# DLRM tower with a compressed interaction network: one more split first-layer chunk, in two buffers, with other places for lookups and for the casts of the tail

## The diff under test

Split chunks become 1, 2, 4 and 5 and use two buffers in turn (`pair_hi` and `pair_lo` as before, and the third slots of `cur_hi` and `cur_lo`). The high and low part of a group's first split chunk are made while the group two ahead of it on ScalarE's count is at its last tile, before GpSimd makes the last chunk's pairs. The split of the first-layer weights comes one group sooner on GpSimd; lookups go to other chunks. The places of the first-layer chunks among the banks move. In each bank the product with `lo` goes last, and the wait for `lo_made` goes down to it. In the tail ScalarE makes two of the four float32 `h1` chunks.

```diff
 SPLIT_FROM = 4
-SPLIT = (1, 3, 5)
-SPLIT_HI_AT = {(0, 0): 0, (1, 0): 1, (2, 3): 2}
-SPLIT_LO_AT = {0: 0, 1: 1, 3: 2}
+SPLIT = (1, 2, 4, 5)
+SPLIT_SLOTS = 2
+SPLIT_HI_AT = {(0, 2): 1, (1, 3): 2, (2, 0): 3}
+SPLIT_LO_AT = {0: (1,), 2: (2,), 3: (3,)}
+FIRST_SPLIT_HI_AT = (3, 0)
+FIRST_SPLIT_LO_AT = NC1 - 1
+LOOKUPS_BEHIND = (2, 0, 0, 2, 3, 0, 3)
+AFTER_SPLIT = 4
...
-LAYER1_AT = {(0, 6): 0, (0, 9): 1, (1, 6): 2, (2, 3): 3, (2, 8): 4, (3, 1): 5, (3, 4): 6}
+LAYER1_AT = {(0, 4): 0, (0, 8): 1, (1, 4): 2, (1, 9): 3, (2, 4): 4, (2, 9): 5, (3, 4): 6}
 E_TURN_AT = (0, 2)
 FIRST_LAYER1_AT = {(2, 6): 0, (2, 8): 1, (3, 0): 2, (3, 2): 3, (3, 3): 4, (3, 5): 5, (3, 6): 6}
 FIRST_E_TURN_AT = (2, 4)
...
 SPLIT_Z3_AT = PLAIN + 8
 SPLIT_TOP2_AT = (PLAIN + 12, PLAIN + 16)
+H1_BY_VECTOR = 2
 WARM = 16
 W2_CHUNKS = [slice(f * M, min(F, f + SPLIT_FIELDS) * M) for f in range(PLAIN, F, SPLIT_FIELDS)]
...
         prod = sb("prod", [P, 2, M, SLICES])
         acc = sb("acc", [P, ACC, M])
+        pair_his = (pair_hi[0:KC, :], cur_hi[0:KC, 2, :])
+        pair_los = (pair_lo[0:KC, :], cur_lo[0:KC, 2, :])
         cur2 = sb("cur2", [P, CUR2, M])
         gram = sb("gram", [P, FG, B])
         z1 = sb("z1", [P, B])
...
         top1_done = sem("top1_done")
         h1_hi_made = sem("h1_hi_made")
         h1_made = sem("h1_made")
+        h1_by_scalar = sem("h1_by_scalar")
         h1_lo_made = sem("h1_lo_made")
         top2_done = sem("top2_done")
         h2_made = sem("h2_made")
...
         def splits(group, k):
             return (group - SPLIT_FROM) * len(SPLIT) + k + 1
+        def slot_of(group, k):
+            return (splits(group, k) - 1) % SPLIT_SLOTS
         def ws_of(c):
             return ws[0:KC, c * M:(c + 1) * M]
...
             def split_pairs(group, k):
                 pool.wait_ge(pair_hi_made, splits(group, k))
-                nc.gpsimd.tensor_tensor(pair_lo[0:KC, :], rows[0:KC, 2 + SPLIT[k], :],
-                                        pair_hi[0:KC, :].bitcast(F32), ALU.subtract).then_inc(pair_lo_made, 1)
+                slot = slot_of(group, k)
+                nc.gpsimd.tensor_tensor(pair_los[slot], rows[0:KC, 2 + SPLIT[k], :],
+                                        pair_his[slot].bitcast(F32), ALU.subtract).then_inc(pair_lo_made, 1)
             make_indices(slice(0, 1), NG)
             pool.wait_ge(idx_made, 1)
...
                 gather(2, q)
             for i in range(NG - 1):
                 ahead = list(range(LQ)) if 0 < i < NG - 2 else []
-                if i == SPLIT_FROM:
+                if i == SPLIT_FROM - 1:
+                    ahead = ahead[:LQ - AFTER_SPLIT]
+                if i == SPLIT_FROM - 1:
                     split_ws()
                 for c in range(NC1):
-                    if i >= SPLIT_FROM and c in SPLIT_LO_AT:
-                        split_pairs(i, SPLIT_LO_AT[c])
+                    if i >= SPLIT_FROM:
+                        for k in SPLIT_LO_AT.get(c, ()):
+                            split_pairs(i, k)
+                    if i + 1 >= SPLIT_FROM and c == FIRST_SPLIT_LO_AT:
+                        split_pairs(i + 1, 0)
+                    if i == SPLIT_FROM and c == 0:
+                        for q in range(LQ - AFTER_SPLIT, LQ):
+                            gather(i + 1, q)
                     make_pairs(i + 1, c)
-                    for q in ahead[:2]:
+                    now = 2 if i < SPLIT_FROM else LOOKUPS_BEHIND[c]
+                    for q in ahead[:now]:
                         gather(i + 2, q)
-                    ahead = ahead[2:]
-            for k in range(len(SPLIT)):
+                    ahead = ahead[now:]
+                assert not ahead
+            for k in range(1, len(SPLIT)):
                 split_pairs(NG - 1, k)
             pool.wait_ge(layer1_chunks, layer1_through(NG - 1, NC1 - 1))
             nc.gpsimd.memset(dense, 0.0).then_inc(dense_zero, 1)
...
             def split_pairs(group, k):
                 c = SPLIT[k]
                 wait_pairs(act, group, c)
-                if k > 0:
-                    act.wait_ge(layer1_chunks, layer1_through(group, SPLIT[k - 1]))
+                if k >= SPLIT_SLOTS:
+                    act.wait_ge(layer1_chunks, layer1_through(group, SPLIT[k - SPLIT_SLOTS]))
                 elif group > SPLIT_FROM:
-                    act.wait_ge(layer1_chunks, layer1_through(group - 1, SPLIT[-1]))
-                nc.scalar.copy(pair_hi[0:KC, :], rows[0:KC, 2 + c, :]).then_inc(pair_hi_made, 1)
+                    act.wait_ge(layer1_chunks, layer1_through(group - 1, SPLIT[k - SPLIT_SLOTS]))
+                nc.scalar.copy(pair_his[slot_of(group, k)], rows[0:KC, 2 + c, :]).then_inc(pair_hi_made, 1)
             def copy_first_e(h):
                 act.wait_ge(e_turned, h + 1)
...
                     last.then_inc(act_products, 1)
                     if SPLIT_FROM <= i + 1 < NG and (q, r) in SPLIT_HI_AT:
                         split_pairs(i + 1, SPLIT_HI_AT[q, r])
+                    if SPLIT_FROM <= i + 2 < NG and (q, r) == FIRST_SPLIT_HI_AT:
+                        split_pairs(i + 2, 0)
                     if i == NG - 1 and (q, r) == DENSE_AT:
                         act.wait_ge(dense_in, 16 * 6)
                         nc.scalar.copy(pair_hi[:, :], dense).then_inc(dense_hi_made, 1)
...
                 act.wait_ge(top1_done, c + 1)
                 nc.scalar.activation(h1_hi[:, c, :], ring(TAIL + c)[:, :], ACT.Relu,
                                      bias=bt1[:, c:c + 1]).then_inc(h1_hi_made, 1)
+            for c in range(H1_BY_VECTOR, H1 // P):
+                nc.scalar.activation(h1[:, c, :], ring(TAIL + c)[:, :], ACT.Relu,
+                                     bias=bt1[:, c:c + 1]).then_inc(h1_by_scalar, 1)
             act.wait_ge(top2_done, 1)
             nc.scalar.activation(h2[:, 0, :], et[:, :], ACT.Relu, bias=bt2[:, 0:1]).then_inc(h2_made, 1)
             for h in range(2):
...
             dve.wait_ge(weights_in, 16 * 4)
             for c in range(H1 // P):
                 dve.wait_ge(h1_hi_made, c + 1)
-                nc.vector.tensor_scalar(h1[:, c, :], ring(TAIL + c)[:, :], bt1[:, c:c + 1], 0.0, ALU.add,
-                                        ALU.max).then_inc(h1_made, 1)
-                dve.wait_ge(h1_made, c + 1)
+                if c < H1_BY_VECTOR:
+                    nc.vector.tensor_scalar(h1[:, c, :], ring(TAIL + c)[:, :], bt1[:, c:c + 1], 0.0, ALU.add,
+                                            ALU.max).then_inc(h1_made, 1)
+                    dve.wait_ge(h1_made, c + 1)
+                else:
+                    dve.wait_ge(h1_by_scalar, c - H1_BY_VECTOR + 1)
                 nc.vector.tensor_tensor(h1_lo[:, c, :], h1[:, c, :], h1_hi[:, c, :].bitcast(F32),
                                         ALU.subtract).then_inc(h1_lo_made, 1)
...
                     pe.wait_ge(ws_lo_made, k + 1)
                 pe.wait_ge(pair_lo_made, splits(group, k))
                 w_hi, w_lo = split_ws_of(ws_hi, k), split_ws_of(ws_lo, k)
-                hi, lo = pair_hi[0:KC, :], pair_lo[0:KC, :]
+                hi, lo = pair_his[slot_of(group, k)], pair_los[slot_of(group, k)]
                 nc.tensor.matmul(l1[:, :], w_lo, hi, start=first, stop=False)
                 nc.tensor.matmul(l1[:, :], w_hi, lo, start=False, stop=False)
                 nc.tensor.matmul(l1[:, :], w_hi, hi, start=False, stop=last).then_inc(layer1_chunks, 1)
...
             pe.wait_ge(block_ones, 2 * GT)
             for n in range(NT):
                 i, q = divmod(n, GT)
-                if n == 0:
-                    pe.wait_ge(lo_made, 1)
-                if n == FIRST_T or n >= GT and q == 0:
-                    pe.wait_ge(lo_made, of_group(i))
+                half_through = 1 if n == 0 else of_group(i) if n == FIRST_T or n >= GT and q == 0 else 0
+                wait(pe, hi_made, half_through)
                 hi = cur_hi[:, i % 2, q * P:(q + 1) * P]
                 lo = cur_lo[:, i % 2, q * P:(q + 1) * P]
                 for b in range(NB):
...
                     cols = slice(b * BANK, b * BANK + len(fields(b)) * M)
                     out = ring(k)[:, 0:len(fields(b)) * M]
                     nc.tensor.matmul(out, hi, w1_lo[:, cols], start=True, stop=False)
-                    nc.tensor.matmul(out, lo, w1_hi[:, cols], start=False, stop=False)
-                    nc.tensor.matmul(out, hi, w1_hi[:, cols], start=False, stop=True).then_inc(layer2_bank, 1)
+                    nc.tensor.matmul(out, hi, w1_hi[:, cols], start=False, stop=False)
+                    if b == 0:
+                        wait(pe, lo_made, half_through)
+                    nc.tensor.matmul(out, lo, w1_hi[:, cols], start=False, stop=True).then_inc(layer2_bank, 1)
                     for group, batch in batches_after(i, q, b):
                         make_grams(group * BATCHES + batch)
                     if i == 0 and (q, b) == SECOND_HALF_E_TURN_AT:
```

## The computation

```python
e = jnp.stack([tbl_f[ids[:, f]] for f in range(39)], axis=1)
x0 = xk = e
for W in (f0, f1, f2):                        # (39*39,128), (128*39,128), (128*39,128)
    z = jnp.einsum('bfd,bgd->bfgd', x0, xk).reshape(b, f * g, d)
    xk = jnp.einsum('bpd,pm->bmd', z, W)
    outs.append(xk)
z = jnp.sum(jnp.concatenate(outs, axis=1), axis=-1)
h = jnp.maximum(jnp.concatenate([z, dense_ctx], axis=1) @ W_top1 + b_top1, 0.0)
h = jnp.maximum(h @ W_top2 + b_top2, 0.0)
y = h @ W_top3
```

## Baseline

| of the profiled execution | |
|---|---|
| its own time / span | 629.38 us / 627.5 us |
| TensorE busy | 603.0 us, 96% |
| VectorE busy | 562.9 us, 90% |
| ScalarE busy | 530.5 us, 85% |
| GpSimd busy | 367.1 us, 58% |
| chain that ended last, share of TensorE | 75% |
| ScalarE `pair_hi` casts (L594), 36 of them | 24.6 us |
| GpSimd `pair_lo` subtractions (L527), 36 of them | 46.7 us |

### Profiler output for the unedited kernel

The page is one execution under the profiler, slowest core; times in us unless marked ns, Lnnn a source line. Parts: engine busy times, 40 slices in busy tenths (PEclk is TensorE's granted clock), DMA queues, the critical chain, the costliest instruction groups (busy, mean ns, idle before and its releaser), DMA issues.

```text
span 627.5 us, 10388 instructions
## 1 busy us (share of the span) xinstructions
PE 603.0 (96%) x2993; PEld 467.8 (75%) x2993; DVE 562.9 (90%) x1201; ACT 530.5 (85%) x1730; POOL 367.1 (58%) x322
## 2 busy tenths in 40 slices
PE   0899999999999999999999999999999999999998
PEld 0786777777777778777777877777877777776675
DVE  3598989897999999998999999999999999999994
ACT  2386888897989898989989898989898998999682
POOL 6875858496858575757567675757575330335500
DMA  5654322322322223231322232222323110401000
GB/s 159 169 131 123 85 63 81 88 63 69 73 70 65 61 67 73 56 84 44 80 60 57 69 74 65 69 60 67 73 54 72 52 48 5 172 7 53 16 0 1
DMA packets 70160, 43.62 MB, mean 70 GB/s; under 512 B 48627, under 2 KB 55219, under 8 KB 69974
## 3 DMA queue, kind: packets, MB, share of 16 engines
q1 hardware_dynamic: 63258, 39.09, 23.5%
q0 software_dynamic: 5120, 1.29, 2.3%
q10 hardware_dynamic: 1724, 2.56, 1.3%
HBM read 39.57 MB, written 2.07 MB: 66 GB/s over the span
## 4 chain that ended last, share of the span: by engine, by line
PE 75%; POOL 8%; DVE 6%; DMA 5%; issue 2%; SPq 2%; ACT 2%; DVEq 0%; ACTq 0%; POOLq 0%
PE l L962 19%; PE l L964 18%; PE l L963 18%; PE l L892 7%; POOL looked L507 4%; POOL rows L516 3%; PE l L918 2%; DMA rows<-scratch 2%; DVE cur L781 2%; PE l L900 1%; PE l L901 1%; PE l L902 1%; PE l L1005 1%; ACT prod L655 1%; DMA looked<-table,raw_ids 1%
## 5 line engine op out<-in xcount | busy, mean ns | idle before, releaser
L655 ACT ACTIVATE prod<-l,e_tile 128x128 f32<-128x128 f32 x1536 | 452.9, 525 | 31.0 <-PE l L964 24.2
L962 PE MATMUL l<-w_lo,cur_hi 128*128 128x512 f32 (+1 forms) x640 | 279.6, 437 | 2.2 <-issue 1.0
L964 PE MATMUL l<-w_hi,cur_hi 128*128 128x512 f32 (+1 forms) x640 | 247.1, 386 | 0.0
L963 PE MATMUL l<-w_hi,cur_lo 128*128 128x512 f32 (+1 forms) x640 | 246.9, 386 | 0.0
L781 DVE TENSOR_REDUCE cur<-prod 128x64 f32<-128x1664 f32 (+1 forms) x128 | 234.7, 1834 | 0.1
L811 DVE SCALAR_TENSOR_TENSOR acc<-l,e_tile,acc 128x128 f32<-128x128 f32 x704 | 201.2, 342 | 23.9 <-PE l L964 23.5
L516 POOL TENSOR_TENSOR rows<-rows 117x512 f32<-117x512 f32 x105 | 135.4, 1298 | 93.5 <-DMA rows<-scratch 92.9
L507 POOL DMA_INDIRECT looked<-table,raw_ids x150 | 147.1, 981 | 35.7 <-issue 30.7
L962 PEld LDWEIGHTS l<-w_lo,cur_hi 128*128 128x128 f32 x640 | 120.2, 188 | 43.6 <-ACT prod L655 8.6
L963 PEld LDWEIGHTS l<-w_hi,cur_lo 128*128 128x128 f32 x640 | 120.5, 188 | 36.6 <-issue 16.6
L964 PEld LDWEIGHTS l<-w_hi,cur_hi 128*128 128x128 f32 x640 | 120.1, 188 | 24.6
(11 more groups left out here) (104 smaller groups left out, 337.8 us busy)
## 6 DMA issues: line engine op xcount, KB each, us to landing
rows<-scratch SPq DMA_DIRECT2D x120, 234.0 KB
looked<-table,raw_ids POOLq DMA_INDIRECT x160, 4.6
rows<-f SPq DMA_DIRECT2D x1, 2496.0 KB, 10.4
e_block<-e_tile SPq DMA_DIRECT2D x128, 9.8 KB
rows<-scratch_first SPq DMA_DIRECT2D x12, 117.0 KB
gram<-f SPq DMA_DIRECT2D x1, 1344.0 KB, 9.9
scratch<-looked SPq DMA_DIRECT2D x15, 72.0 KB, 2.3
gram<-f ACTq DMA_DIRECT2D x1, 768.0 KB, 4.9
```

The source lines that it names most:

```text
L655: last = nc.scalar.activation(prod[:, par, :, r * FB + j], bank[:, j * M:(j + 1) * M], ACT.Copy, scale=e_tile[:, i % 2, q, f:f + 1])
L962: nc.tensor.matmul(out, hi, w1_lo[:, cols], start=True, stop=False)
L963: nc.tensor.matmul(out, lo, w1_hi[:, cols], start=False, stop=False)
L964: nc.tensor.matmul(out, hi, w1_hi[:, cols], start=False, stop=True).then_inc(layer2_bank, 1)
```

## Expected

TensorE was taken to bound the kernel, busy all 34.10 us of a steady group. Gains of 1.9 + 1.8 + 0.9 + 0.3 = 4.9 us off 628.84 gave 623.9 us; predicted 624.0 us, range 621.5 to 627.2 us.

## On the chip

Slower: a run takes 1.5% more time than it did.

The changed kernel took 636.61 us (median of 6 runs, 634.23 to 639.67) against 627.16 us for the kernel before (6 runs), a ratio of 1.0148 with a 95% interval of 1.0113 to 1.0182: slower, where 624.0 us was forecast. The profiled execution took 638.67 us, its span 636.9 us against 627.5.

The account below looks back on a forecast made before the run.

Parts of the forecast that it names:

- work that is off the path: Two buffers, first-layer chunk places and lookups: moving them was given no effect on the time, 0 us.
- The way to the other side: Each group's last tile: ScalarE hands cur_hi over late, TensorE stands 0.7 us at 12 group starts, 8.4 us, about 632.3 us.
- one more split chunk in 12 groups: First layer: a split chunk holds TensorE 0.70 us against 0.86 us plain, 12 x 0.16 = 1.9 us less.
- the first low part's wait at group 4: TensorE's single wait for the first low part, behind GpSimd's weight split and first pair, all 1.8 us taken off.
- tail, from the third layer's last but one set of matmuls to the end: TensorE's 0.9 us wait for the last low part of h1 goes, with two of VectorE's eight operations on ScalarE.
- the wait for cur_lo: TensorE's wait of 0.3 us for cur_lo goes, as two products now run ahead of it.

## Review

### Why the prediction was wrong

**The cause.** The change moved the table lookups to later places, and that made the first pairs of the group ahead come later: 4.6 to 8.6 us behind the third layer's matmuls in the steady groups instead of 0.1 to 0.7 us, and 11.96 instead of 2.83 us at the first split group, where four lookups were held back. GpSimd went through its work in the order written, and the low parts of split chunks 4 and 5, ready to be made, stood behind those pairs: the low part that TensorE waited longest for began 9.4 us after its inputs were there. TensorE waited for low parts 11.6 us in seven waits, against 1.8 us in one. Two comparisons show it. With only the lookups at their old places the kernel took 623.76 us, against 636.61 us for the change as made and 627.2 to 627.3 us for the kernel before. And with the four held-back lookups put back and the others left late it took 632.47 us, but 624.52 us when, on top of that, the low parts were written ahead of the pairs.

**The step that failed.** The prediction gave the two buffers, the places and the lookups nothing, as "work that is off the path". Of the lookups this was wrong: with their new places TensorE waited 11.6 us for low parts and ran about 2.6 us longer at the lower clock behind the longest wait; with their old places, and everything else as changed, it waited 2.8 us and the clock did not fall. The trace of before had a warning that the prediction does not mention, GpSimd's largest wait, for rows coming back from scratch. Before, and after (total, times, longest):

```profile
POOL rows L516 <- DMA rows<-scratch: 92.9, 29, 7.9
...
POOL rows L533 <- DMA rows<-scratch: 122.0, 25, 9.6
```

Before, TensorE waited only 1.8 us for GpSimd in the whole span; the change put work that TensorE needs soon behind a wait that it made longer. In the changed kernel GpSimd is 60% busy and holds TensorE up all the same.

**The way to the other side was the wrong one.** As the way to a slower kernel the prediction named ScalarE, handing cur_hi (the high part of the second layer's input) over late at each group's start. No wait of that kind appeared. In an undisturbed group ScalarE was busy 30.93 us, not more than the 31.23 us of before, although it makes one more cast, for which the prediction had added 0.68 us.

**The gains are there; their size is less sure.** In the run with the held-back lookups put back and the low parts written ahead of the pairs (624.52 us) no wait for a low part hides them. Its profiled execution against that of the kernel before:

| term | forecast, us | measured, us | from |
|---|---|---|---|
| one more split chunk in 12 groups | 1.9 | 1.7 | eleven groups of 33.97 against 34.11 us, times 12 |
| the first low part's wait at group 4 | 1.8 | 2.0 | that group 34.44 against 36.47 us |
| tail, from the third layer's last but one set of matmuls to the end | 0.9 | 1.3 | 74.09 against 75.43 us |
| the wait for cur_lo | 0.3 | about 0.3 | 0.26 us before, none in that run |

The forecast sum is 4.9 us, the measured one 5.3 us, and the two profiled spans, 622.0 and 627.5 us, differ by 5.5 us. The medians of that series differ by 2.8 us only: the profiled execution of before (629.38 us) was slower than its median, the other (623.87 us) a little faster. So each gain is seen at about its size in one pair of executions, and whether the runs gain 4.9 us is not shown. That 624.52 us lies near the forecast of 624.0 us is partly luck, since the forecast started from 628.84 us, a median of three that came out higher than the later ones.

**The account.** From the first of the third layer's matmuls to the end, the profiled execution of the changed kernel is 16.3 us longer than that of the run with the low parts first (565.95 against 549.61 us). The waits are 11.6 us of it. The clock behind the 5.92 us wait is about 2.6 us. Each wait also costs something beyond its listed length: the changed kernel's groups with waits of 0.20, 0.59, 1.49 and 1.95 us are 34.35, 34.80, 35.65 and 36.19 us long, 0.18 to 0.27 us more than 33.97 us and the wait together. Seven of these are about 1.5 us. That makes 15.7 us; the other 0.6 us are not assigned.

**Why the two halves do not add up.** With only the four lookups of group 4 put back the kernel took 632.47 us, and with only the later groups' put back 633.79 us; 628.0 and 630.9 us were expected from the changed kernel's listed waits, taking one part away and leaving the other as it was. The other did not stay as it was. In the first run one of the remaining waits was 2.75 us and the clock fell behind it: that group took 38.60 us, 1.9 us more than 33.97 us and the wait together. In the second the old places put two lookups, 2.4 us, in front of the same low part, so its single wait was 8.19 instead of 5.92 us and the group with it 44.45 instead of 42.82 us. The rest of the two misses is not assigned; executions of the changed kernel alone range from 634.23 to 639.67 us.

The Trainium skill, page "Perfetto Trace Analysis" (section "Optimization Strategy"), says a gap that repeats on the engine that should be saturated can mean too few buffers. Here it did not: the run with the low parts ahead of the pairs has the same two buffers, and the gap is gone.

### What to carry to other kernels

Before a change in the order of an in-order queue is called off the path, list for each entry who needs it and when, and what the entries ahead of it wait for; an engine's free time says nothing about that. Put what the bottleneck engine needs soon ahead of what waits for a DMA, above all if the wait is for the next round's data. When places of work that feed a long chain (lookup, write, read back, multiply) move, follow that chain to its end, and look at what stands behind that end.

### What the runs showed of the hardware

A stall of TensorE cost more than its length. Behind idle times of 5.92, 8.19 and 2.75 us the matmuls of 512 columns started 0.43 us apart instead of 0.23 us for a few microseconds, at a granted clock of 0.50 (1.2 GHz); behind one of 1.95 us they went on at 0.23 us and a clock of 1.00 (2.4 GHz). Behind the 2.75 us the first four matmuls still ran 0.23 to 0.31 us apart, and the slow ones began 1.3 us after the restart. The group with the 8.19 us wait took 44.45 us, 10.5 us above an undisturbed one.
